# A Hough and wavelet block on eight cores: a new layout of Hough chunks, vote totals, the transposition of z, and back-projection tiles

## The edit

Hough chunks are now 3 groups of ten angles, each with all 48 rho rows; the votes kept are a rho range per pixel tile and chunk. Vote totals are made for each chunk with a 128-column matrix of ones, so that they stand on all partitions in the layout of the Hough product; VectorE takes the reciprocal of 480 columns per chunk and multiplies straight from PSUM into `ht`, ahead of `spread`. The z statistics are taken from PSUM. z is stored with 30 columns in every 32 and transposed by VectorE in blocks of 32 x 32, so K becomes 128 (4 row classes x 32). The back projection has 3 chunks of angles x 4 windows of 12 rows x 2 image halves, and each product writes the box of pixels that window and chunk meet. Tiles have their own place, are loaded ahead of all pieces and rounded by GpSimd. There are 17 pieces of 1,024 columns for 15 of 1,040. The y convolution's nine steps stand in another order.

```diff
-NCH = RB
-NWIN = 3
-WBLK = NBLK // NWIN
-WROWS = WBLK * NTH
+NCH = 3
+NA = NTH // NCH
+NWIN = 4
+WB = NBLK // NWIN
+CSEG = NBLK * NA                                           # 120
+CROWS = NROW * NA                                          # 480
+WQ = WB * NA                                               # 30
...
+def met_boxes():
+    window = pixel_rows().reshape(NR, BR, WW, NCH, NA) // (WB * RB)
...
+                met = (window[r, :, :, ch] == w).any(2)
+                ys, xs = np.where(met.any(1))[0], np.where(met.any(0))[0]
+                box = (int(ys[0]), int(ys[-1]) + 1, int(xs[0]) // 2 * 2, int(xs[-1]) // 2 * 2 + 2) if len(ys) else None
...
+        def vote_totals(c):                                 # TensorE
...
+                mm = nc.tensor.matmul(bank[TOTAL_BANKS[c]][:, a * NA:b * NA], ones_half[:, :],
+                                      votes_of(ring, c, k).bitcast(BF16)[:, 1::2], start=(k == 0), stop=(k == KP - 1),
...
+            for c in range(NCH):
+                hough(0, c, 0)
+                vote_totals(c)
+                hough(0, c, 1)
...
+            def total_of(c):                                # VectorE
+                dve.wait_ge(sem("total_ps"), c + 1)
+                link(V.tensor_scalar(rtot[:, c, :], bank[TOTAL_BANKS[c]][:, 0:CROWS], 1.0, None, ALU.max))
+                link(V.reciprocal(rtot[:, c, :], rtot[:, c, :]))
+            def ht_norm(g, c):
...
+                V.tensor_tensor(ht[:, :, CSEG * c:CSEG * c + CSEG].rearrange("p t (b a) -> p b t a", a=NA),
+                                by_row(bank[HOUGH_BANKS[c]][:, 0:CROWS]), by_row(rtot[:, c, :]), ALU.mult) \
...
             round_votes(*ROUND_DVE[0])
             rT_lo(0)
             rT_lo(1)
+            round_votes(*ROUND_DVE[1])
+            total_of(0)
+            round_votes(*ROUND_DVE[2])
+            ht_norm(0, 0)
+            for c in range(1, NCH):
+                total_of(c)
+                ht_norm(0, c)
...
-            link(V.transpose(totalT[:, :], bank[TOTAL_BANK][:, 0:TOTCOLS]))
-            link(V.tensor_scalar(tot_col[:, :], totalT[:, ::32], 1.0, None, ALU.max))
-            link(V.reciprocal(tot_col[:, :], tot_col[:, :]))
-            V.transpose(total[:, :], tot_col[:, :].unsqueeze(2).to_broadcast([128, TOTCOLS // 32, 32]))
...
-            def transposes(g, n):                           # TensorE
...
-                    mm = nc.tensor.transpose(bank[2 + m % 2][0:WROWS, 128 * j:128 * j + 128],
-                                             z[:, J * g + j, c0:c0 + WROWS], ident[:, :])
+            def z_transpose(m):                             # VectorE
...
+                V.transpose(zt[:, m % 2, :, :, :].rearrange("p j w c -> p j (w c)"),
+                            z[:, J * g:J * g + J, c, :, :].rearrange("p j w q -> p j (w q)"))
...
-                    return nc.tensor.matmul(bank[banks + r][:, a * BR * BC:b * BR * BC],
-                                            zT[0:WROWS, g, n, l, t, :, :].rearrange("p j c -> p (j c)"),
-                                            tiles_of(1, TOFF[i][r], TOFF[i][r] + (b - a) * BR * BC),
+                    return nc.tensor.matmul(
+                        bank[NR * g + r][:, :].rearrange("p (y x) -> p y x", x=WW)[:, y0:y1, x0:x1],
+                        zT[:, g, c, l, w, :, :].rearrange("p j c -> p (j c)"),
+                        tiles[:, o:o + (y1 - y0) * (x1 - x0)].rearrange("p (y x) -> p y x", x=x1 - x0),
...
+            for c in range(NCH):                            # GpSimd
+                pool.wait_ge(sem(f"tiles_in{c}"), 16)
+                pool.tensor_copy(tiles[:, TCH[c]:TCH[c + 1]], tiles_in[:, TCH[c]:TCH[c + 1]])
...
-            for t in range(RB):
-                hough(1, t)
-            spread(1)
+            for c in range(NCH):
+                hough(1, c, 0)
+                hough(1, c, 1)
+            rho_conv(3)
+            spread(1)
```

More of the change, by code:

```diff
@@ L43, with pixel_rows @@
 NBLK = -(-(2 * REACH + 1) // RB)
-ROW1 = ROW0 + RB * NBLK
-SEG = NBLK * NTH
-NOUT = NBLK + 2
-ZSEG = NOUT * NTH
-NCH = RB
+NROW = RB * NBLK
+NCH = 3
[3 more added lines that the diff above has]
+CSEG = NBLK * NA
+SEG = NCH * CSEG
+NOUT = NBLK + 2
+CZ = NOUT * NA
+ZSEG = NCH * CZ
+CROWS = NROW * NA
+WQ = WB * NA
+assert WQ <= 32 and NWIN * WB == NBLK and NCH * NA == NTH
 BR, BC = 16, 8
 NR, NC = HH // BR, WW // BC
-def kept_blocks():
+def pixel_rows():
     angle = np.arange(NTH) * (np.pi / 2 / NTH)
@@ L56, in kept_blocks, with kept_rows @@
     rho = (j[:, :, None] - (WW - 1) / 2) * np.cos(angle) + ((HH - 1) / 2 - i[:, :, None]) * np.sin(angle)
-    row = np.round(rho).astype(int).reshape(NR, BR, NC, BC, NTH).transpose(0, 2, 1, 3, 4).reshape(KP, -1) + REACH
+    return np.round(rho).astype(int) + REACH
+def kept_rows():
+    row = pixel_rows().reshape(NR, BR, NC, BC, NCH, NA).transpose(4, 0, 2, 1, 3, 5).reshape(NCH, KP, -1)
     kept = []
-    for t in range(RB):
-        met = [r[r % RB == t] // RB for r in row]
+    for met in row:
@@ L61, in kept_blocks @@
         span = [[int(m.min()), int(m.max()) + 1] for m in met]
         span[int(np.argmin([a for a, _ in span]))][0] = 0
-        span[int(np.argmax([b for _, b in span]))][1] = NBLK
+        span[int(np.argmax([b for _, b in span]))][1] = NROW
         kept.append(span)
     return kept
-KEPT = kept_blocks()
+def met_boxes():
+    window = pixel_rows().reshape(NR, BR, WW, NCH, NA) // (WB * RB)
+    boxes = []
+    for ch in range(NCH):
+        boxes.append([])
+        for w in range(NWIN):
+            boxes[-1].append([])
+            for r in range(NR):
+                met = (window[r, :, :, ch] == w).any(2)
+                ys, xs = np.where(met.any(1))[0], np.where(met.any(0))[0]
+                box = (int(ys[0]), int(ys[-1]) + 1, int(xs[0]) // 2 * 2, int(xs[-1]) // 2 * 2 + 2) if len(ys) else None
+                boxes[-1][-1].append(box)
+    return boxes
@@ L71 @@
+KEPT = kept_rows()
+BOXES = met_boxes()
 CHOFF, KOFF = [], []
 _o = 0
-for _t in range(RB):
+for _span in KEPT:
     CHOFF.append(_o)
     KOFF.append([])
-    for _a, _b in KEPT[_t]:
+    for _a, _b in _span:
         KOFF[-1].append(_o)
-        _o += (_b - _a) * NTH
+        _o += (_b - _a) * NA
 CHOFF.append(_o)
[L80 to L83, removed]
-BEYOND = B * (NRHO - RB * NOUT) * NTH / RB
-NWIN = 3
-WBLK = NBLK // NWIN
-WROWS = WBLK * NTH
@@ L91 @@
[L91 to L110, removed]
@@ L111 @@
-assert all(met_columns(*TILES[0], r) == (0, NC) for r in range(NR))
-TOTCOLS = -(-SEG // 32) * 32
-WARM_START, WARM_RT, WARM_SPREAD, WARM_V, WARM_NORM, WARM_L1 = 4, 1, (3, 2), 3, 11, (1, 1, 3, 2, 4)
+NVOTE = _o
+TOFF, TCH = [], []
+_o = 0
+for _ch in range(NCH):
+    TCH.append(_o)
+    TOFF.append([])
+    for _w in range(NWIN):
+        TOFF[-1].append([])
+        for _box in BOXES[_ch][_w]:
+            TOFF[-1][-1].append(_o)
+            if _box:
+                _o += (_box[1] - _box[0]) * (_box[3] - _box[2])
@@ new lines, with both_kept @@
+TCH.append(_o)
+NTILE = _o
+def both_kept():
+    hough = np.zeros((KP, 128, NRHO, NTH), bool)
+    back = np.zeros((HH, WW, NRHO, NTH), bool)
+    for ch in range(NCH):
+        a = slice(NA * ch, NA * ch + NA)
+        for k, (lo, hi) in enumerate(KEPT[ch]):
+            hough[k, :, ROW0 + lo:ROW0 + hi, a] = True
+        for w in range(NWIN):
+            rows = slice(ROW0 + RB * WB * w, ROW0 + RB * WB * (w + 1))
+            for r, box in enumerate(BOXES[ch][w]):
+                if box:
+                    back[BR * r + box[0]:BR * r + box[1], box[2]:box[3], rows, a] = True
+    back = back.reshape(NR, BR, NC, BC, NRHO, NTH).transpose(0, 2, 1, 3, 4, 5).reshape(KP, 128, NRHO, NTH)
+    return hough & back
@@ L191, in new @@
             return at(name, shape, dt, place(n))
[L194 to L202, removed]
+        r_raw = place(4 * NVOTE)
+        r_votes = place(4 * NVOTE)
+        r_tiles = place(4 * NTILE)
+        r_q = place(4 * 2 * B * ZSEG)
+        r_z = place(4 * B * NCH * 128)
+        r_ht = place(4 * RB * SEG)
+        r_rtot = place(4 * NCH * CROWS)
+        r_rest = base[0]
+        assert 4 * RB * SEG >= 2 * 4 * J * 128 and 4 * NCH * CROWS >= 4 * PIECE
+        r_sb = new("r_sb", [128, NPIX])
+        early = [new(f"early_piece{n}", [128, PIECE]) for n in range(EARLY)]
         X = new("X", [128, B, NPIX])
@@ L220, in hough_haar_program @@
[L220 to L230, removed]
@@ L231, in hough_haar_program @@
-        h2 = at("h2", [128, J, 512], F32, r_ring)
-        devs = at("devs", [128, 2, NPIX], F32, r_raw)
+        pad_i = new("pad_i", [128, G, HH + 2, WW + 2])
+        raw = at("raw", [128, NVOTE], F32, r_raw)
+        ring = at("ring", [128, NVOTE], F32R, r_votes)
+        tiles_in = at("tiles_in", [128, NTILE], F32, r_tiles)
+        tiles = at("tiles", [128, NTILE], F32R, r_tiles)
+        ht4 = at("ht4", [128, 2, B, NCH, CZ], F32R, r_q)
+        zT = at("zT", [128, G, NCH, 2, NWIN, J, CW], F32R, r_q)
@@ new lines, in hough_haar_program @@
```

(182 more changed lines are left out.)

465 lines of the change are left out of this document (183 added, 282 removed).

## What the kernel has to compute

```python
# x: (8, 128, 32, 32); vote: (1024, 89*30) binary, one rho row per pixel and angle
y = conv1x1(x, W_to, b_to)                                  # 128 -> 32 channels
total = jnp.maximum(vote.sum(axis=0), 1.0)
ht = jnp.einsum('bcp,pq->bcq', relu(y).reshape(B, 32, P), vote) / total
z = conv(ht.reshape(B, 32, 89, 30), W_filt, pad 4 along rho) + b_filt      # 9 taps along rho
z = relu(batchnorm(z, gamma_f, beta_f))                     # statistics over the batch
iht = jnp.einsum('bcq,pq->bcp', z.reshape(B, 32, 89*30), vote) / 32
h2 = conv3x3(concat([y, iht]), W_cat) + b_cat
x1 = batchnorm(x + conv1x1(h2, W_from, b_from), gamma, beta)  # statistics over the batch
out = haar_block(x1)      # Haar transform, 1x1 fusion, spatial and channel gates, inverse transform
```

## Where the time went without the edit

| | before |
|---|---|
| time, median of 3 | 132.19 us (131.86 to 134.38) |
| profiled execution: own time / span of its slowest core | 133.41 / 131.5 us |
| spans of the eight cores | 128.9 to 131.5 us |
| TensorE matmul busy | 113.3 us (86%) |
| TensorE weight load busy | 78.2 us (59%) |
| VectorE / ScalarE / GpSimd busy | 64.3 / 54.9 / 18.4 us |
| DMA | 22.12 MB |
| votes for Hough, all chunks (360 x 4 + 375 x 2 + 390 + 345 KB) | 2,925 KB |
| back-projection tiles (1920 + 1320 + 1200 KB on 120 partitions) | 4,440 KB, 9,472 columns |

### Profiler output for the unedited kernel

The page is one execution under the profiler, slowest core; times in us unless marked ns, Lnnn a source line. Parts: engine busy times, 40 slices in busy tenths (PEclk is TensorE's granted clock), DMA queues, the critical chain, the costliest instruction groups (busy, mean ns, idle before and its releaser), DMA issues.

```text
span 131.5 us, 2813 instructions; the slowest of 8 cores (128.9 to 131.5 us)
## 1 busy us (share of the span) xinstructions
PE 113.3 (86%) x1177; PEld 78.2 (59%) x1177; DVE 64.3 (49%) x146; ACT 54.9 (42%) x101; POOL 18.4 (14%) x47
## 2 busy tenths in 40 slices
PE   7959997797999979989999999999996888897800
PEld 4312487667499949934488868866742334685600
DVE  0014687289555146768839710050008997422480
ACT  0040447606473105456993330073003999642500
POOL 7300000000000000000000000001029200292291
PEclk9999999999999999999999999999999999999995
DMA  4799999999999989999999993000000000000004
GB/s 25 229 308 266 321 318 321 321 332 203 222 184 305 369 235 225 187 217 223 361 342 300 263 327 120 10 0 5 5 0 0 5 0 0 0 0 0 5 7 164
DMA packets 6485, 22.12 MB, mean 168 GB/s; under 512 B 1109, under 2 KB 1501, under 8 KB 6109
## 3 DMA queue, kind: packets, MB, share of 16 engines
q1 hardware_dynamic: 6325, 21.77, 58.2%
q10 hardware_dynamic: 144, 0.13, 0.3%
HBM read 21.37 MB, written 0.52 MB: 166 GB/s over the span
## 4 chain that ended last, share of the span: by engine, by line
PE 55%; DMA 12%; DVE 9%; issue 7%; ACT 6%; SPq 5%; POOL 3%; POOLq 1%; DVEq 0%
PE psum L684 14%; PE psum L608 13%; DMA raw<-votec 12%; PE psum L597 7%; PE psum L555 7%; SPq L407 3%; ACT devs L983 3%; PE psum L529 3%; PE psum L670 2%; PE psum L754 2%; PE psum L520 1%; PE psum L769 1%; SPq L411 1%; DVE zst L1138 1%; POOL lifted L373 1%
## 5 line engine op out<-in xcount | busy, mean ns | idle before, releaser
L555 PE MATMUL psum<-ring,rT 128*128 128x180 f32 (+4 forms) x128 | 16.0, 279 | 1.8 <-ACT ring L848 1.6
L555 PEld LDWEIGHTS psum<-ring,rT 128*128 128x128 f32 x128 | 15.0, 191 | 2.7 <-issue 1.8
L597 PE MATMUL psum<-ht,w_rho_r 128*128 128x360 f32 (+1 forms) x72 | 13.1, 334 | 0.8 <-ACT ht L848 0.7
L597 PEld LDWEIGHTS psum<-ht,w_rho_r 128*128 128x128 f32 x72 | 11.9, 188 | 2.4 <-issue 1.9
L529 PE MATMUL psum<-rT 128*128 128x512 f32 x37 | 11.5, 425 | 1.5 <-DVE X L1268 1.4
L492 POOL PARTITION_ALL_REDUCE inexact<-rest x1 | 0.6, 564 | 85.3 <-ACT image_piece L880 85.3
L684 PE MATMUL psum<-tiles_later,zT 120*128 120x512 f32 (+2 forms) x64 | 11.6, 336 | 0.0
L684 PEld LDWEIGHTS psum<-tiles_later,zT 120*128 120x128 f32 x64 | 9.8, 189 | 1.4
L608 PE MATMUL psum<-pad,w 32*32 32x512 f32 x288 | 10.5, 599 | 0.0
L983 ACT ACTIVATE devs<-X,small 128x1024 f32<-128x1024 f32 x8 | 9.2, 1151 | 2.3 <-DVE small L1273 2.3
L608 PE MATMUL psum<-pad_i,w 32*32 32x512 f32 x288 | 10.1, 596 | 0.0
(11 more groups left out here) (166 smaller groups left out, 152.7 us busy)
## 6 DMA issues: line engine op xcount, KB each, us to landing
image_piece<-rest SPq DMA_DIRECT2D x9, 520.0 KB, 15.4
X<-x SPq DMA_DIRECT2D x8, 512.0 KB, 13.2
back_piece<-rest SPq DMA_DIRECT2D x4, 520.0 KB, 14.1
tiles_first_in<-votet SPq DMA_DIRECT2D x1, 1920.0 KB, 19.9
raw<-votec SPq DMA_DIRECT2D x4, 360.0 KB, 11.8
tiles_later_in<-votet SPq DMA_DIRECT2D x1, 1320.0 KB, 15.7
tiles_later_in<-votet SPq DMA_DIRECT2D x1, 1200.0 KB, 20.4
raw_piece<-rest SPq DMA_DIRECT2D x2, 520.0 KB, 16.1
```

The costliest lines, as they stand in the source:

```text
L555: mm = nc.tensor.matmul(bank[HOUGH_BANKS[g][t]][:, a * NTH:b * NTH], rT[:, l, k, g, :], votes_of(ring, t, k), start=(k == 0 and l == 0), s ...
L597: mm = nc.tensor.matmul(o[:, c0:c0 + n], w_rho_r[:, wl, s, :], ht4[:, hl, b, ZSEG - n:ZSEG], start=first, stop=(s == 2 and hl == 1))
```

## On the chip

The kernel now needs 2.4% less time.

| | before | after |
|---|---|---|
| time, median of 10 runs | 132.71 us (131.86 to 134.38) | 129.43 us (128.55 to 129.88) |
| ratio | | 0.9763, 95% interval 0.9725 to 0.9802 |
| span of the slowest core in the profiled execution | 131.5 us | 128.2 us |
| spans of the eight cores | 128.9 to 131.5 us | 125.8 to 128.2 us |
| mean granted TensorE clock by core | 0.982 to 0.993 | 0.946 to 0.960 |

The account below looks back on a forecast made before the run. It took the last votes and then VectorE to bound the start, and gapless TensorE the part behind the z statistics. 132.2 - 9.0 - 3.4 - 0.3 + 3.5 + 0.5 = 123.5 us, between 118 and 128.

Parts of the forecast that it names:

- The back projection and transposes: Behind the z statistics: 88 box matmuls take 12.8 us, gaining 5.9, and hidden new transposes gain 3.1; 9.0 us together.
- The front: Ahead of the first rho convolution: votes about 2 us earlier, but three reciprocals on VectorE; start at 34 us, 3.5 lost.
- the reciprocal's price: VectorE's reciprocal of 480 columns per chunk: 6.5 ns a column, 3.1 us each, three between votes and spread.
- the forecast's terms: First convolution's start: from about 19 us, total 3.7, rounding 0.6, product 0.6, twice 4.3, then 1.1; given as 34 us.
- The wait's effect on the clock: TensorE's longer wait ahead of the first rho convolution may add 0.5 us.
- The second half of the batch: Second half: 48 Hough matmuls for 64 save 1.7 us, third rho convolution in a shortened gap 1.7, last statistics 0.3.

## Review

### Why the prediction was wrong

The main cause of the outcome is a gain of 9.05 us in the stretch from the z statistics to the end of the 3x3 convolutions, most of it from fewer streamed columns (4.9 us, an estimate from 13,520 columns at the 0.36 ns that forced whole half images measured) and no TensorE transposes (3.1 us). Of this gain 6.2 us are given back before the second Hough product: 3.4 us because the first rho convolution waits for three reciprocals of 480 columns on VectorE (3.15 us each), and 2.8 us because TensorE, idle for 6.1 us meanwhile, comes back at half its clock. With the reciprocals replaced by a cheap instruction the kernel took 119.32 us; with them kept and TensorE kept busy through the wait by dummy matmuls, 125.98 us; as changed, 129.43 us.

- **The back projection and transposes, 9.0 us forecast: right in size.** The stretch shrank from 39.18 to 30.13 us. The products went from 18.7 to 12.89 us (12.8 forecast, with 88 matmuls for the real 84 and 5,900 columns for the real 6,092), and 3.1 us of transposes went. The rest of the stretch nearly cancels on the slowest core: one y step (1.1 us) moved ahead of it, and TensorE loses 0.8 us in it, of which the cause was not found; three of the eight cores lose nothing there. Products forced to whole half images took 19.61 us and the kernel 136.46 us.
- **The front, 3.5 us lost forecast, 3.37 measured: right in mechanism and in the reciprocal's price, and partly by luck in size.** The reciprocal was read from two tiny instructions (177 ns at 4 columns, 229 at 12), giving 6.5 ns a column and 3.1 us; it measured 3.15 us, (3153 - 229) / 468 = 6.2 ns a column, where a multiplication of the same columns took 0.42 us. The first convolution came at 33.95 us, forecast 34. But the forecast's terms add up to 33.6, VectorE's chain began at 18.05 us and not 19, and from its last product to the convolution it took 2.06 us and not 1.1: the spread's 26 recorded matmuls took 1.47 us at half clock, against 0.85 where the reciprocals were replaced and the clock stayed whole. These errors cancel. The Trainium skill, "VectorE: DVE Perf Modes", section "First, the fixed hardware budget", says that reciprocal is an iterative divide with a repeat count of 8; at the 0.96 GHz of that page's specifications I estimate 4.0 us from it. The trace agrees that a reciprocal's column is dear beside a multiplication's; on the size the two differ, and the measured 3.15 us decide.
- **The wait's effect on the clock, 0.5 us forecast: a step that failed.** The granted clock fell to 0.50 just before 30 us, after TensorE had been idle since 25.8, and stayed there to 40 us. At that clock the first 18 convolution matmuls took 5.87 us for 3.23. That the wait causes it is shown: with 13 more dummy matmuls in the wait the clock stayed at 1.00, the 18 matmuls took 3.2 us, and the ratio to the kernel before fell from 0.9763 to 0.9542, 2.9 us. The price measured 2.8 us. It had been named without a row behind it, although the length of the wait followed from the same sum that gave the late start. The Trainium skill, "TensorE: Matmul & The Clock Gate", section "What's actually happening", says that the clock gate follows how busy TensorE has been recently; the trace agrees, with 6.1 us of wait and 10 us at half clock.
- **The second half of the batch, 3.7 us gained forecast: the other step that failed; 0.29 us came.** Its Hough product did fall by 1.73 us (forecast 1.7). Between it and the next convolution, with image 3's convolution counted on both sides, 1.06 us were won for 1.7. But from the start of the last four rho convolutions to the first aggregate matmul it took 9.52 us for 7.61, and the two aggregate matmuls with what stands between them took 0.59 longer, where 0.3 less had been forecast. The sum had treated the convolutions as bound by TensorE, as they were in the kernel before: 36 matmuls without a gap. ScalarE's program has a z copy ahead of a later image's input copy, as it had before; but the z copy now waits for VectorE's statistics, which the change takes from PSUM ahead of it, so that TensorE waits for the statistics of its own output. The four convolutions took 7.24 us for 6.22. With the four input copies put first in ScalarE's order they ran without a gap, and Hough's end to the last convolution's end fell from 10.39 to 9.17 us. Two y steps instead of one stand ahead of the first aggregate: 1.1 us, and the stretch behind the statistics has one step less, so by the lines this part is moved and not lost; it wasn't tried alone. And three of VectorE's short statistics instructions took 1.31 us beside GpSimd; with GpSimd's work moved they took 0.62, but no change of the kernel's time could be resolved.

The two failed steps account for the miss: 2.3 us too little for the clock and 3.4 us too much for the second half make 5.7 us. A gain of 8.7 us was forecast and the span fell by 3.3, so 5.4 are missing; the small differences of the other stretches are the rest. What the second half's side losses would give back is less than their lengths: with the dummy matmuls, ScalarE's input copies first, GpSimd's weights made later and one y step moved behind the statistics, all together, the ratio was 0.9443 (0.9375 to 0.9511), not told apart from the dummy matmuls alone at 0.9542 (0.9479 to 0.9606). In that trace the two gains ahead of the second aggregate matmul came (3.1 us), and 1.9 us were lost again in the y steps behind it, 1.1 for the moved step and the rest because TensorE lost more time there than in the changed kernel, for a cause that stays open.

### What to carry to other kernels

When a change makes one engine the bottleneck of a stretch, work out how long TensorE then sits idle and price the matmuls behind that wait at half clock too; here, on the slowest core, 6.1 us of idling were followed by 10 us at half clock, which added 2.8 us to the 3.4 of the wait itself, and dummy matmuls in the wait bought the 2.8 back. Before moving a small quantity to all partitions in a long layout, price each operation on it by its slope per column: the reciprocal had cost 0.23 us on 12 columns and cost 9.5 us in all on 3 x 480. When a copy gets a new wait, look at what stands behind it in the same engine's program: the spread images were ready, and the copies that hand them to the convolution stood behind copies that waited for statistics. And a step of TensorE's own work, moved to where TensorE is the limit too, shortens one stretch and lengthens the next.

### What the runs showed of the hardware

GpSimd's work in SBUF lengthens some VectorE instructions with SBUF inputs. Two with two SBUF inputs lasted until past the end of a GpSimd cast that had begun before them: 384 columns took 1.62 us beside a cast and 0.55 without, a pass over 635 columns 2.38 us instead of 0.88. Three instructions of 18 columns took 1.31 us in sum beside GpSimd's additions and scaling, and 0.62 with these moved away. The Trainium skill, "SBUF — State Buffer", section "Who interferes with whom", says that a VectorE instruction with two SBUF inputs contends with a GpSimd instruction that reads SBUF, and that the ports they share are locked exclusively; the cast that ends at 32.90 us and the VectorE instruction of 0.55 us of work that starts at 31.69 and ends at 33.31 agree. A subtraction of 360 columns with one input in PSUM kept its length beside a cast: on the slowest core of the changed kernel two that lay wholly within the cast of 34.80 to 36.79 us took 0.52 us each, as the ones outside it.

TensorE's products into boxes of PSUM rows did not suffer from their layout: 84 products of 290 columns on average took 153 ns each (12.89 us), and the same 84 over whole half images of 512 columns 233 ns (19.61 us). A line through the two gives 191 ns, an estimate, for the 395 columns that a product of the kernel before had on average; it took 194 ns.
